# Indices spread by a product, x transposed into x1's banks, diagonals laid by two engines, W and B on one queue

## What was changed

The index list is no longer loaded a second time to all 128 partitions; one row of it, turned to float32, is multiplied by a column of ones into a PSUM bank, from which VectorE makes the mask. Each group's diagonal is laid by VectorE (first two blocks) and GpSimd (last two) together. For the first four groups the blocks are the plain L0 weights, and x itself comes in by a transpose accumulated in the same PSUM bank; `w0_one`, weights plus identity, is made by GpSimd later, for groups 4 to 7. All of Wg, Wu and B for the first half is issued by SyncE, in the order Wg, Wu, B. The warming matmuls are 4 + 1 + 1 + 1 in place of 9 + 3, and three steps of VectorE's order change places. The diff's core, with declarations left out:

```diff
-    WARM, WARM_MORE = 9, 3
+    WARM, WARM_MORE = 4, 1
...
+        idx_ps = up_ps[1][:, 0:S]
...
             load_x(sp, 2)
-            load_w(sp, Wg, 0, 0)
-            load_w(sp, Wu, 0, 0)
-            for n in range(0, N, 2):
+            for k in range(K):
+                load_w(sp, Wg, 0, k)
+            for k in range(K):
+                load_w(sp, Wu, 0, k)
+            for n in range(N):
                 load_b(sp, 0, n)
-                load_b(sp, 0, n + 1)
...
-        def adapters(eng, g):
+        def adapters(eng, g, ss=range(SG)):
             _, ns = nc.values_load_multi_w_load_instructions(
-                idx_i[0:1, SG * g:SG * (g + 1)], engines=[eng], min_val=0, max_val=N - 1,
+                idx_i[0:1, SG * g + ss[0]:SG * g + ss[-1] + 1], engines=[eng], min_val=0, max_val=N - 1,
                 skip_runtime_bounds_check_because="adapter indices are 0..N-1")
             return ns
 
-        def diagonal(eng, g, ns):
-
-            if g >= GU:
+
+        DIAG = (range(0, SG // 2), range(SG // 2, SG))
+
+        def diagonal(eng, half_, g, ns):
+
+            if g == 0:
+                eng.wait_ge(zero_ready, 1)
+                eng.wait_ge(w0_in, 16)
+            elif g >= GU:
+                eng.wait_ge(w0_one_ready, 1)
                 eng.wait_ge(x1T_done, g - GU + 1)
-            elif g < 2:
-                eng.wait_ge(zero_ready, 1)
-                eng.wait_ge(w0_one_ready, 1)
-            for s in range(SG):
+            whole = w0_rep if g < GU else w0_one
+            for s, n in zip(DIAG[half_], ns):
                 at = slice(s * C, (s + 1) * C)
                 last = eng.tensor_copy(w0_diag[at, g % GU, at],
-                                       w0_one[at, bass.ds(ns[s], 1), :].rearrange("p a c -> p (a c)"))
-            last.then_inc(diag_ready[g % 2], 1)
+                                       whole[at, bass.ds(n, 1), :].rearrange("p a c -> p (a c)"))
+            last.then_inc(diag_ready[half_], 1)
...
             pool.wait_ge(idx_in, 16)
-            for g in range(1, G, 2):
-                diagonal(pool, g, adapters(ENG.Pool, g))
+            first = [adapters(ENG.Pool, g, DIAG[1]) for g in range(2)]
+            pool.wait_ge(row_ready, 1)
+            for g in range(GU):
+                diagonal(pool, 1, g, first[g] if g < 2 else adapters(ENG.Pool, g, DIAG[1]))
+            pool.wait_ge(diag_ready[1], GU)
+            pool.wait_ge(ident_c_ready, 1)
+            pool.tensor_tensor(w0_one[:], w0_rep[:], ident_c[:].unsqueeze(1).to_broadcast([P, N, C]), ALU.add
+                               ).then_inc(w0_one_ready, 1)
+            for g in range(GU, G):
+                diagonal(pool, 1, g, adapters(ENG.Pool, g, DIAG[1]))
...
             act.dma_start(w0_rep[:], w0).then_inc(w0_in, 16)
             load_x(act, 1)
-            act.dma_start(idx_all[:], idx.partition_broadcast(P)).then_inc(idx_all_in, 16)
             act.dma_start(a_raw[:], A_in).then_inc(a_in, 16)
-            load_w(act, Wg, 0, 1)
-            load_w(act, Wu, 0, 1)
...
+            def spread_idx():
+
+                pe.wait_ge(idx_f_ready, 2)
+                pe.matmul(idx_ps, one_row[:], idx_f[:], start=True, stop=True).then_inc(idx_spread, 1)
+
+            def turn_x(g):
+
+                if g == 0:
+                    pe.wait_ge(ident_ready, 1)
+                pe.wait_ge(x_in[(0, 1, 2, 2)[g]], 16)
+                x_by_k = x_sb[:, g].rearrange("q (p k) -> q k p", k=K)
+                for k in range(K):
+                    pe.matmul(x1T_ps(g)[:, k], x_by_k[:, k], ident[:], is_transpose=True, start=(k == 0), stop=False,
+                              skip_group_check=True)
+
             def l0(g):
-                pe.wait_ge(diag_ready[g % 2], g // 2 + 1)
-                pe.wait_ge(x_in[(0, 1, 2, 2, 3, 3, 3, 3)[g]], 16)
+                for eng_diag in diag_ready:
+                    pe.wait_ge(eng_diag, g + 1)
+                if g >= GU:
+                    pe.wait_ge(x_in[3], 16)
                 if g >= GU + 2:
                     pe.wait_ge(xT_ready, x1T_taken(g - 2))
                 elif g >= GU:
@@ -498,11 +534,14 @@
                 x_by_k = x_sb[:, g % GU].rearrange("q (p k) -> q k p", k=K)
                 ps = x1T_ps(g)
                 for k in range(K):
-                    mm = pe.matmul(ps[:, k], x_by_k[:, k], w0_diag[:, g % GU], start=True, stop=True)
+                    mm = pe.matmul(ps[:, k], x_by_k[:, k], w0_diag[:, g % GU], start=(g >= GU and k == 0), stop=True,
+                                   skip_group_check=True)
                 mm.then_inc(x1T_done, 1)
 
             def rank_in(h):
 
+                if h == 1:
+                    pe.wait_ge(table_own_ready, 1)
...
             warm(WARM)
-            for g in range(GU):
-                l0(g)
+            spread_idx()
+            warm(WARM_MORE)
+            turn_x(0)
+            turn_x(1)
+            warm(WARM_MORE)
+            l0(0)
+            l0(1)
+            turn_x(2)
+            turn_x(3)
+            l0(2)
+            l0(3)
             warm(WARM_MORE)
             rank_in(0)
             rank_in(1)
...
+            dve.memset(one_row[:], 1.0).then_inc(idx_f_ready, 1)
...
+            dve.tensor_copy(row_nf[:], row_n[:]).then_inc(dve_step, 1)
...
             def table_mask():
-                dve.wait_ge(idx_all_in, 16)
-                dve.tensor_tensor(table_own[:], idx_all[:], row_n[:].to_broadcast([P, S]), ALU.is_equal
-                                  ).then_inc(dve_step, 1)
+                dve.wait_ge(idx_spread, 1)
+                dve.wait_ge(dve_step, 4)
+                dve.tensor_tensor(table_own[:], idx_ps, row_nf[:].to_broadcast([P, S]), ALU.is_equal
+                                  ).then_inc(table_own_ready, 1)
...
-            last.then_inc(dve_step, 1)
+            last.then_inc(ident_c_ready, 1)
             dve.wait_ge(idx_in, 16)
-            own_0 = adapters(ENG.DVE, 0)
-            dve.wait_ge(dve_step, 4)
-            dve.wait_ge(w0_in, 16)
-            dve.tensor_tensor(w0_one[:], w0_rep[:], ident_c[:].unsqueeze(1).to_broadcast([P, N, C]), ALU.add
-                              ).then_inc(w0_one_ready, 1)
-            diagonal(dve, 0, own_0)
-            diagonal(dve, 2, adapters(ENG.DVE, 2))
+            dve.tensor_copy(idx_f[:], idx_i[:]).then_inc(idx_f_ready, 1)
+            first = [adapters(ENG.DVE, g, DIAG[0]) for g in range(2)]
+            diagonal(dve, 0, 0, first[0])
+            diagonal(dve, 0, 1, first[1])
+            table_mask()
+            diagonal(dve, 0, 2, adapters(ENG.DVE, 2, DIAG[0]))
+            diagonal(dve, 0, 3, adapters(ENG.DVE, 3, DIAG[0]))
             x1_lo(0)
             a_rest(0)
             x1_lo(1)
             a_rest(1)
             x1_lo(2)
             x1_lo(3)
-            table_mask()
             ranks_place(0)
             weight_lo(0, 0)
+            ranks_place(1)
+            weight_lo(1, 0)
             ranks_lo(0)
-            weight_lo(1, 0)
-            ranks_place(1)
             b_rest(0)
             ranks_lo(1)
             weight_lo(0, 1)
             weight_lo(1, 1)
             b_rest(1)
-            diagonal(dve, 4, adapters(ENG.DVE, 4))
             for j in range(KK):
                 hidden(j)
                 if j + 2 < KK:
                     weight_lo(0, j + 2)
                     weight_lo(1, j + 2)
                     b_rest(j + 2)
-                if j == 2:
-                    diagonal(dve, 6, adapters(ENG.DVE, 6))
+                if j < GU:
+                    diagonal(dve, 0, GU + j, adapters(ENG.DVE, GU + j, DIAG[0]))
```

More of the change, by code:

```diff
@@ L60, in cond_resid_kernel @@
         idx_i = sb("idx_i", [1, S], I32)
-        idx_all = sb("idx_all", [P, S], I32)
+        idx_f = sb("idx_f", [1, S])
+        one_row = sb("one_row", [1, P])
         own = sb("own", [P, SG])
@@ L64, in cond_resid_kernel @@
         row_n = sb("row_n", [P, 1], I32)
+        row_nf = sb("row_nf", [P, 1])
         row_bit = sb("row_bit", [P, 1], I32)
@@ L114, in cond_resid_kernel @@
         idx_in = sem("idx_in")
-        idx_all_in = sem("idx_all_in")
         w0_in = sem("w0_in")
@@ L129, in cond_resid_kernel @@
         own_ready = sem("own_ready")
+        ident_c_ready = sem("ident_c_ready")
         zero_ready = sem("zero_ready")
@@ L133, in cond_resid_kernel @@
         consts_ready = sem("consts_ready")
+        idx_f_ready = sem("idx_f_ready")
+        idx_spread = sem("idx_spread")
+        table_own_ready = sem("table_own_ready")
+        turn_done = sem("turn_done")
         diag_ready = [sem(f"diag_ready{i}") for i in range(2)]
@@ L323, in gather_ad @@
                     pool.wait_ge(ad_in, 16)
-                    pool.wait_ge(diag_ready[1], G // 2)
+                    pool.wait_ge(diag_ready[1], G)
                 if g >= 2:
@@ L721, in ranks_place @@
                 if h == 0:
-                    dve.wait_ge(dve_step, 5)
+                    dve.wait_ge(table_own_ready, 1)
```

## The computation

```python
# x: 32 sequences x 32 rows x 256; idx: 32 adapter numbers 0..7, one a sequence
x = x + einsum('bct,bcd->bdt', x, L0_weights[idx])        # a 32x32 mix a sequence
def lora(x, W, A, B):
    return einsum('bsd,df->bsf', x, W) + einsum('bsr,brf->bsf', einsum('bsd,bdr->bsr', x, A[idx]), B[idx])
h = silu(lora(x, Wg, Ag, Bg)) * lora(x, Wu, Au, Bu)       # 256 -> 1024, rank 16
return x + lora(h, Wd, Ad, Bd)                            # 1024 -> 256
```

## The kernel as it stood

| what | before |
|---|---|
| median of 3 runs | 123.7 us (122.78 to 124.5) |
| the profiled execution's own time | 123.61 us |
| its span in the trace | 121.8 us |
| TensorE busy | 114.7 us (94%) |
| VectorE busy | 63.6 us (52%) |
| ScalarE busy | 56.7 us (47%) |
| GpSimd busy | 14.9 us (12%) |
| DMA | 8.40 MB, mean 69 GB/s |

### Profiler output for the unedited kernel

How to read it: one execution, slowest core, us unless ns; L and a number is a source line. 1 busy time by engine, 2 the same in 40 slices (tenths; PEclk the granted TensorE clock), 3 DMA queues, 4 the chain that set the end, 5 groups by cost and what they waited for, 6 DMA issues and landing times.

```text
span 121.8 us, 1997 instructions
## 1 busy us (share of the span) xinstructions
PE 114.7 (94%) x633; PEld 101.7 (83%) x633; DVE 63.6 (52%) x141; ACT 56.7 (47%) x114; POOL 14.9 (12%) x56
## 2 busy tenths in 40 slices
PE   6964979999999999999999999999999999999991
PEld 6954948888888888999999888888888889999980
DVE  4615499969859994563553427322433243324221
ACT  0507479996698845164265228223422342232320
POOL 4541000910000004402303002100000000000000
PEclk9999999999999999999999999999999999999999
DMA  4599999213600000001111201000000000001102
GB/s 114 123 366 254 319 253 297 76 40 112 260 0 3 0 0 27 22 0 43 43 52 40 65 28 37 0 0 5 0 0 0 0 0 0 0 0 48 43 13 76
DMA packets 6572, 8.40 MB, mean 69 GB/s; under 512 B 1314, under 2 KB 4514, under 8 KB 6562
## 3 DMA queue, kind: packets, MB, share of 16 engines
q1 hardware_dynamic: 5698, 7.21, 20.1%
q10 hardware_dynamic: 864, 1.07, 2.8%
HBM read 7.23 MB, written 1.05 MB: 68 GB/s over the span
## 4 chain that ended last, share of the span: by engine, by line
PE 82%; DMA 9%; DVE 2%; ACTq 2%; ACT 2%; issue 1%
DMA w_raw<-in_Wu 9%; PE y_ps L610 8%; PE y_ps L609 8%; PE y_ps L608 8%; PE up_ps L547 6%; PE gate_ps L547 6%; PE gate_ps L551 6%; PE gate_ps L545 6%; PE up_ps L551 6%; PE up_ps L545 6%; PE up_ps L562 3%; PE gate_ps L562 3%; PE up_ps L561 3%; PE up_ps L560 3%; PE gate_ps L561 3%; PE gate_ps L560 3%
## 5 line engine op out<-in xcount | busy, mean ns | idle before, releaser
L765 DVE TENSOR_TENSOR sg<-up_ps,sg 128x512 f32<-128x512 f32 x16 | 11.1, 692 | 20.9 <-PE up_ps L562 18.1
L608 PE MATMUL y_ps<-wdx,hT_hi 128*128 128x320 f32 (+1 forms) x64 | 20.8, 324 | 0.0
L610 PE MATMUL y_ps<-wdx,hT_lo 128*128 128x320 f32 (+1 forms) x64 | 19.7, 308 | 0.0
L609 PE MATMUL y_ps<-wdx,hT_hi 128*128 128x320 f32 (+1 forms) x64 | 19.7, 307 | 0.0
L405 ACT ACTIVATE hT_hi<-sg 128x512 fp32r<-128x512 f32 x16 | 10.1, 631 | 19.5 <-DVE sg L765 19.5
L329 POOL COPY ad_grp<-ad_raw 128x128 f32 x32 | 10.4, 368 | 56.7 <-DVE wdx L751 44.8
L769 DVE TENSOR_TENSOR hT_lo<-sg,hT_hi 128x512 fp32r<-128x512 f32 x16 | 11.0, 689 | 4.9 <-ACT hT_hi L405 4.9
L399 ACT ACTIVATE sg<-gate_ps 128x512 f32<-128x512 f32 x16 | 9.6, 599 | 7.4 <-PE gate_ps L562 6.4
L609 PEld LDWEIGHTS y_ps<-wdx,hT_hi 128*128 128x128 f32 x64 | 12.1, 189 | 0.0
L608 PEld LDWEIGHTS y_ps<-wdx,hT_hi 128*128 128x128 f32 x64 | 12.1, 189 | 0.0
L610 PEld LDWEIGHTS y_ps<-wdx,hT_lo 128*128 128x128 f32 x64 | 12.0, 188 | 0.0
(11 more groups left out here) (109 smaller groups left out, 206.6 us busy)
## 6 DMA issues: line engine op xcount, KB each, us to landing
b_raw<-in_B_all SPq DMA_DIRECT2D x16, 64.0 KB, 5.6
bd_raw<-in_B_all SPq DMA_DIRECT2D x32, 32.0 KB, 2.1
w_raw<-in_Wd SPq DMA_DIRECT2D x2, 512.0 KB, 3.7
out_dram<-out_sb SPq DMA_DIRECT2D x8, 128.0 KB, 1.7
w_raw<-in_Wg SPq DMA_DIRECT2D x3, 256.0 KB, 6.7
w_raw<-in_Wu SPq DMA_DIRECT2D x3, 256.0 KB, 7.6
ad_raw<-in_A_down SPq DMA_DIRECT2D x1, 512.0 KB, 6.7
x_sb<-in_x SPq DMA_DIRECT2D x1, 512.0 KB, 7.7
```

What stands on the lines that cost most here:

```text
L608: pe.matmul(ps, hT_hi[:, t, group(g)], hi, start=(start and t == ts[0]), stop=False, skip_group_check=True)
L609: pe.matmul(ps, hT_hi[:, t, group(g)], lo, start=False, stop=False, skip_group_check=True)
L610: mm = pe.matmul(ps, hT_lo[:, t, group(g)], hi, start=False, stop=(stop and t == ts[-1]), skip_group_check=True)
L765: dve.tensor_tensor(sg[:, j % 2], up_ps[j % 2][:], sg[:, j % 2], ALU.mult).then_inc(h_ready, 1)
```

## On the chip

New time over old: 0.9846, so faster.

| | median us | runs | span of the profiled run |
|---|---|---|---|
| before | 123.62 | 12 (122.07 to 124.5) | 121.8 |
| after | 121.47 | 12 (120.45 to 121.89) | 119.7 |

The ratio is 0.9846, with a 95% interval of 0.9807 to 0.9886: 1.5% faster, clear of the noise, but within 2%. The gain of the medians is 2.15 us where 3.0 were forecast. A ratio and its interval are taken only from runs within 1.5% of the kernel's fastest one, a median in us from all runs, which is why 2.15 us (1.7%) stands beside 1.5% here, and further down 121.21 us beside a ratio of 0.972, which rests on three of five runs.

A forecast was written before the change was run, and what follows sets the result against it. The prediction took the kernel as bound by TensorE except at its start: 2.7 us from earlier rank products plus 1.3 from the wait for Wu, less 1.0 for the clock, net 3.0 of 123.7, so 120.7 us; range 118.8 to 122.8.

The forecast's parts named there:

- the start alone changes: Whole kernel: nothing of the tiles from 19 us on is removed; the gain is how much earlier the steady tiles begin.
- A_in rounded at 7.3 us: Kernel start: with no index list ahead of it on its queue, A_in was estimated at 7.3 us, against 10.02 before.
- two slow microseconds are worth about 1.2 us at 350 GB/s: Transfers at the start, 64 GB/s while the list lands: at 350 GB/s the slow stretch is worth about 1.2 us.
- The rank products 0.74 us behind A_in, at 8.0, a gain of 2.7 us: Kernel start: rank products follow A_in by 0.74 us as before, so start at about 8.0 instead of 10.76, gaining 2.7.
- the transposes fill idle time: TensorE at the start: the new transposes of x fill idle time; no size was given.
- x's third load and the diagonals order nothing: Kernel start: x's third load comes sooner, the diagonals end near 5.6 us, and neither orders the end.
- One microsecond taken back for a slow TensorE: Kernel start: with 7 warming products for 12, transposes and rank products may run at the slow pace; 1.0 us off the gain.
- The wait for Wu and the idle time behind it gone, 1.3 us: Between rank products and first rank terms: the wait for Wu and idle PE time before 17.64 mostly vanish, another 1.3 us.
- Wu near 9 and B near 11.5: Kernel start: estimated times of the Wu and B operands once no list is ahead of A_in, near 9 and 11.5 us.
- The list as the cause of the slow transfers: Kernel start: the spread index list, 5.3 us to land, was read as the cause of transfers falling to 64 GB/s.

## Afterwards

### Why the prediction was right in its direction and too large in its size

The prediction was 120.7 us, 3.0 us of gain, with a chance of 0.62 for over 2% and 0.32 for within 2%; measured were 121.47 us, a gain of 2.15 us, by the ratio 1.5%, so the less likely of the two came. In this part the rank products are the matmuls of x1 with the A matrices, and the rank terms the first hidden tile's products of the ranks with B.

**The main cause of the measured outcome.** Before, the start of the kernel hung on the load of Wu, which let ScalarE go on only at 13.90 us; then the rounding of the ranks, step by step, brought the first tile's rank terms at 17.64. The change takes Wu off that path, and the rank terms start at 15.60; the 104.1 us behind them are as before within 0.1 us. Either of its two transfer parts did that by itself. With the index list's load replaced by the product and nothing else changed, the kernel took 121.8 us (ratio 0.9837) and Wu was rounded at 11.87; with W and B moved to one queue and VectorE's new order of the first ranks, the list still loaded, it took 122.05 us (0.9843) and Wu was rounded at 12.18; the whole change took 121.47 us (0.9846). The gains do not add, since behind Wu three more ends stand within 1 us, each given by the start of the rank terms: TensorE's own stream (15.60 in the changed kernel), A_in behind the list (16.05 with queue and order changed), and B (15.17 with list and queue changed and TensorE quick, 15.25 with three warming products less).

**That the start alone changes: right.** The distance from the first rank terms to the end is 104.0 to 104.3 us in all eight traces.

**A_in rounded at 7.3 us: right in its number, by luck** (7.29). A_in had landed by about 5.7 (1.66 + 4.0, issue and time to landing); its rounding stands behind x1's first in ScalarE's order, and that one waited for TensorE until 7.01. The prediction meant an arrival. Its side sum, that two slow microseconds are worth about 1.2 us at 350 GB/s, is short by their rates: from 4 to 6 us the kernel before moved 64 and 85 GB/s, 551 KB too little, which is 1.6 us.

**The rank products 0.74 us behind A_in, at 8.0, a gain of 2.7 us: this step failed.** They started at 9.90, a gain of 0.86; even with the microsecond that the prediction took back for the clock they are 0.9 us late. The distance of 0.74 was read from a trace where TensorE had long been waiting for A_in; when A_in comes first, TensorE's own queue sets the start. From the product that spreads the index list, at 3.48 us, to the end of the rank products TensorE has no idle time after the change, and the eight new transposes of x, the spread product and three warming products stand in it. The prediction said that the transposes fill idle time, and never added up the stream itself, 6.4 us from that product to the rank products. That x's third load and the diagonals order nothing was right: TensorE waited for neither. With the three single warming products left out and nothing else changed, the rank products started at 8.66.

**One microsecond taken back for a slow TensorE: the cost came, the reason given is not borne out.** The stream up to 9.1 us ran at the slow pace, where the kernel before was quick from 5.2 in its trace. An estimate of what that costs comes from two kernels with the same TensorE instructions, whose 22 passes before the rank products took 4.65 us at the slow pace and 2.57 at the quick one. But the prediction put the slow pace down to the fewer warming products. With six at the start instead of four the quick pace came near 8.3 us and the rank products started at 9.79 as against 9.90; with four and the list's load put back it came at 8.4; with all nine and only the list's load dropped the pace stayed slow until about 10.

**The wait for Wu and the idle time behind it gone, 1.3 us: right in size.** From the rank products to the rank terms it was 6.88 us before and 5.70 after, 1.18 less. The arrivals were estimated too early, Wu near 9 and B near 11.5: with the changed kernel's three single warming products left out, ScalarE waited for Wu until 12.11 and for B until 14.02. So a quicker stream alone would not have given the forecast 3 us: in the run where list, queue and VectorE's order were changed but x1's old way and the old warming stayed, the rank products started at 8.10 and the rank terms came at 15.17, 2.5 us sooner than before and no more.

**The list as the cause of the slow transfers: half right.** Put back into the changed kernel, the list's load cut the transfers of 4 to 5 us from 381 to 174 GB/s and delayed A_in's landing by 3.1 us (5.7 to 8.7), but the 64 GB/s of the kernel before did not come back, and the time moved by less than its interval (121.91 us).

Open stays what the new way to x1 is worth by itself. With the old way, the old diagonals and the old warming put back, list and queue changed, the kernel took 121.21 us (0.972, interval 0.9615 to 0.9825, five runs): nothing shows that the new way brings any gain, and a loss is not shown either. VectorE's new order was not run apart from the queue. Before, ScalarE sat idle 0.77 us for the step of VectorE that the order moves ahead, so with Wu as late as before the order might be worth up to 0.8 us by itself, an estimate that no run tests; with Wu rounded at 12.18 it should not matter, as the old chain of 3.74 us behind Wu would end near 15.9, within TensorE's 16.05.

### What to carry to other kernels

When one late operand ends a stretch, write down where each other chain would end it before pricing its removal; here four ends lay within 2.5 us, and two remedies measured 1.6% each by themselves (the queue's with VectorE's order), the change that holds both 1.5%. An engine that waits in the old trace has its own queue of steps: add them up at their pace, for they become the path as soon as the operand is early. Filler products meant to warm TensorE are on the path too then; 1.2 us of the rank products' start hung on three of them, and 0.35 us of the rank terms'. A number that is hit is no proof of its reason: look in the trace for what released that step.

### What the runs showed of the hardware

TensorE's quick pace began at different places in the same TensorE instructions. A 128-column matmul record takes 421 ns at the slow pace and some 281 at the quick one, although the granted clock in the windows reads 1.00, which is the 2.4 GHz level, in both; the rows show the change of pace and not its cause. The group of the last `l0` products in two runs with the same TensorE instructions (busy us, mean ns of one), first with the list alone (9.3 to 10.4 us), then with list and queue changed (5.5 to 7.5 us):

```profile
L511 PE MATMUL side_ps<-w_diag,x_sb 128*128 128x128 f32 x2 | 0.6, 421 | 0.0
```

```profile
L510 PE MATMUL side_ps<-w_diag,x_sb 128*128 128x128 f32 x4 | 0.6, 282 | 0.0
```

The run with the list alone was slow until about 10 us and the run with list and queue quick from about 5.3; the kernel before was quick from 5.2 us, the one with only the queue and VectorE's order changed from about 7.1; the changed kernel from about 9.1, with the list's load put back from 8.4. In each of these three pairs TensorE's instructions are the same. The same stretch of 22 passes and its way to the rank products took 4.65 us (5.77 to 10.42) and 2.57 us (5.53 to 8.10). The Trainium skill, on the page "TensorE: Matmul & The Clock Gate", section "What's actually happening", says that the change of clock comes from a monitor that runs free of the kernel's start, so that its moment varies, by plus or minus 500 ns. If the change of pace is that change of clock, which the granted clock of 1.00 does not show, the traces agree that its moment varies; the size differs, as it came 4.1 us after the first matmul in the kernel before and nearly 9 after it with the list alone, and the measurement decides. One trace for each kernel does not show how often either case comes, and whether it explains the spread of the runs (119.91 to 122.46 us with list and queue changed) was not measured.

The load of one short list to 128 partitions, 16 KB in all, took 4.5 to 5.3 us to land, and with it transfers of 256 KB on both queues took longer. From the changed kernel to the same with the load put back, the time from issue to landing went from 4.0 to 6.6 us for A_in on ScalarE's queue, and from 3.9 to 5.4 for x's third load on SyncE's. In the kernel before, where half of W followed on ScalarE's queue too, they were 7.9 and 5.6.
